# A turned order of phases in two node stages of a graph network, and the norm's scale and shift moved to VectorE in three

**Profile.** How to read it: one execution, slowest core, us unless ns; L and a number is a source line. 1 busy time by engine, 2 the same in 40 slices (tenths; PEclk the granted TensorE clock), 3 DMA queues, 4 the chain that set the end, 5 groups by cost and what they waited for, 6 DMA issues and landing times. The chain is left out here.

```text
span 4712.3 us, 74697 instructions
## 1 busy us (share of the span) xinstructions
PE 3276.4 (70%) x15619; PEld 2577.8 (55%) x15620; DVE 2572.4 (55%) x7632; ACT 1820.0 (39%) x4057; POOL 2682.4 (57%) x3428
## 2 busy tenths in 40 slices
PE   0125666666663998777899962777888867867676
PEld 0112333355553887666799961565444346656666
DVE  6965666544444433555455547655776667742222
ACT  0003444355552665444200001333555645544443
POOL 0006777677773333777677751334882057767777
PEclk9987999987776999999755556999999989986656
DMA  8907999988884998788433332775667867765554
GB/s 211 246 18 215 297 292 292 283 270 252 256 250 131 290 286 269 250 256 258 145 107 109 107 83 98 245 238 180 202 202 228 282 211 238 241 215 150 151 151 118
DMA packets 699668, 980.26 MB, mean 208 GB/s; under 512 B 76345, under 2 KB 396559, under 8 KB 697374
## 3 DMA queue, kind: packets, MB, share of 16 engines
q1 hardware_dynamic: 474566, 533.21, 36.6%
q10 hardware_dynamic: 153832, 260.30, 17.4%
q0 software_dynamic: 70976, 183.89, 13.9%
HBM read 541.25 MB, written 435.86 MB: 207 GB/s over the span
## 5 line engine op out<-in xcount | busy, mean ns | idle before, releaser
L1370 POOL TENSOR_SCALAR n_hid<-n_x,n_rs,n_nb 128x128 f32<-128x128 f32 x1176 | 510.2, 448 | 258.6 <-DVE n_nb L1362 258.3
L786 PE MATMUL l_ps<-l_m,l_hot 128*128 x1568 | 354.3, 403 | 155.7 <-DVEq L772 155.2
L2327 POOL DMA_INDIRECT l_m<-all_P,l_pay x391 | 390.1, 998 | 124.8 <-issue 90.8
L927 POOL DMA_INDIRECT n_ea<-all_ea_by_edge,n_idx x392 | 371.9, 949 | 133.6 <-issue 119.1
L1557 POOL DMA_INDIRECT gf_f<-all_feat,gf_pay x392 | 376.1, 960 | 122.5 <-issue 119.2
L1107 PE MATMUL sc_ps<-sc_q,sc_hot_t 128*128 x1568 | 321.0, 375 | 177.4 <-ACTq L1088 176.0
L1048 POOL DMA_INDIRECT sc_kv<-all_kv,sc_pay x392 | 374.4, 955 | 120.0 <-issue 117.9
L949 PE MATMUL n_ps_o<-all_wall,n_hidt 128*128 128x400 f32 (+1 forms) x782 | 328.7, 562 | 158.9 <-DVE n_o L967 158.6
L786 PEld LDWEIGHTS l_ps<-l_m,l_hot 128*128 128x128 f32 x1568 | 311.6, 297 | 198.9 <-issue 198.1
L1107 PEld LDWEIGHTS sc_ps<-sc_q,sc_hot_t 128*128 128x128 f32 x1568 | 285.9, 267 | 213.1 <-issue 211.7
L1609 PEld LDWEIGHTS gf_ps_e<-att_node_er,gf_hot_t 128*128 128x128 f32 x1568 | 354.1, 330 | 2.1 <-issue 2.0
(11 more groups left out here) (382 smaller groups left out, 7147.9 us busy)
## 6 DMA issues: line engine op xcount, KB each, us to landing
all_kv<-n_o SPq DMA_DIRECT2D x130, 396.0 KB, 3.5
all_sums<-bs_y ACTq DMA_DIRECT2D x98, 514.0 KB, 4.2
n_x<-all_x SPq DMA_DIRECT2D x196, 256.0 KB, 3.5
mlp_z<-all_turned SPq DMA_DIRECT2D x108, 256.0 KB, 4.3
all_turned<-mlp_y ACTq DMA_DIRECT2D x108, 256.0 KB, 3.9
sc_q<-all_q SPq DMA_DIRECT2D x98, 272.0 KB, 4.8
all_q<-n_o SPq DMA_DIRECT2D x130, 204.0 KB, 4.2
all_feat<-n_feat SPq DMA_DIRECT2D x98, 264.0 KB, 2.7
```

Source lines behind the costliest of these rows:

```text
L786: nc.tensor.matmul(ps[:, bass.ds(node[q], width)], hot[:, h, q, :], flat[:, bass.ds(tile[q], width)], start=False, stop=True, skip_group_c ...
L927: pool.indirect_dma_start(ea[:, r % ES, q, :], None, t["ea_by_edge"], bass.IndirectOffsetOnAxis(ap=idx[:, e:e + 1].bitcast(U32), axis=0)). ...
L1370: ins = self.nc.gpsimd.tensor_scalar(out[:, q, :], x[:, q, :], self.rs[:, s, q:q + 1], self.nb[:, s, q:q + 1], ALU.mult, ALU.add)
L2327: pool.indirect_dma_start(m[:, e % RING, :], None, t["P3"], bass.IndirectOffsetOnAxis(ap=pay[:, e:e + 1].bitcast(U32), axis=0)).then_inc(g ...
```

**Timings so far.**

- time, median of 3 (lowest to highest): 4708.55 us (4707.99 to 4708.86)
- the profiled execution's own time: 4714.05 us
- its span in the trace: 4712.3 us
- granted clock of TensorE, mean: 0.831
- busy: PE, DVE, ACT, POOL: 70%, 55%, 39%, 57%
- `after_attention`: about 1882 to 2292 us of the span
- `before_mlp`: about 3240 to 3580 us
- `after_mlp`: about 3790 to 4185 us

**Computes.**

```python
h = jnp.maximum(_layernorm(x, axis=-1), 0.0)
x = x + _L0_gnn_ref(h, edge_index, edge_weight, ...)   # attention over edges, output @ Wo.T + bo
h = jnp.maximum(_layernorm(x, axis=-1), 0.0)
x = x + _L1_gnn_ref(h, ..., src, dst)                  # feat = h @ W.T, el, er, softmax per target, sum
h = jnp.maximum(_layernorm(x, axis=-1), 0.0)
x = x + _L2_gnn_ref(h, edge_index, edge_attr_128, ...) # [h, mean of edge attributes, u] through 3 x (linear, relu, batch norm)
h = jnp.maximum(_layernorm(x, axis=-1), 0.0)
x = x + _L3_gnn_ref(h, edge_index, W, b)               # [h, mean of neighbours' h] @ W.T + b

def _layernorm(x, axis=-1, eps=1e-05):
    m = jnp.mean(x, axis=axis, keepdims=True)
    v = jnp.var(x, axis=axis, keepdims=True)
    return (x - m) / jnp.sqrt(v + eps)
```

**Modification.**

`norm.apply` is issued on VectorE in all three stages, with its own place in VectorE's order; GpSimd keeps the bias or the scaling by the degree. In `after_attention` and `after_mlp` the phases now stand in rising order of their lags on every engine but GpSimd, and the lags are larger; `after_mlp` has rings of 6 groups in place of 4. In `before_mlp` the order is kept and the new phase stands last in VectorE's step.

```diff
@@ -1362,12 +1362,12 @@
         self.nc.vector.scalar_tensor_tensor(self.nb[:, s, :], self.mv[:, s, :, 0], -1.0, self.rs[:, s, :], ALU.mult, ALU.mult
                                             ).then_inc(self.ready, 1)
 
-    def apply(self, pool, g, out, x, done):
+    def apply(self, dve, g, out, x, done):
 
         s = g % self.slots
-        pool.wait_ge(self.ready, g + 1)
+        dve.wait_ge(self.ready, g + 1)
         for q in range(Q4):
-            ins = self.nc.gpsimd.tensor_scalar(out[:, q, :], x[:, q, :], self.rs[:, s, q:q + 1], self.nb[:, s, q:q + 1], ALU.mult, ALU.add)
+            ins = self.nc.vector.tensor_scalar(out[:, q, :], x[:, q, :], self.rs[:, s, q:q + 1], self.nb[:, s, q:q + 1], ALU.mult, ALU.add)
         ins.then_inc(done, 1)
 
 
@@ -1418,7 +1418,7 @@
             def store_feat(g):
                 sp.wait_ge(f_ready, g + 1)
                 sp.dma_start(f_rows[:, g * Q4 * FEAT:(g + 1) * Q4 * FEAT], feat[:, g % B, :, :].rearrange("p q c -> p (q c)")).then_inc(f_put[g % B], 16)
-            in_turn(GROUPS, (8, store_feat), (5, store_x1), (0, load))
+            in_turn(GROUPS, (0, load), (5, store_x1), (10, store_feat))
             for s in range(B):
                 sp.wait_ge(x1_put[s], 16 * len(range(s, GROUPS, B)))
                 sp.wait_ge(f_put[s], 16 * len(range(s, GROUPS, B)))
@@ -1432,11 +1432,7 @@
                 pool.wait_ge(x_got[s], given_by(g, B))
                 nc.gpsimd.tensor_tensor(x[:, s, :, :], x[:, s, :, :], c["bo"][:, :].unsqueeze(1).broadcast_to([P, Q4, C]), ALU.add).then_inc(biased, 1)
 
-            def apply(g):
-                if g >= B:
-                    pool.wait_ge(h_ps, g - B + 1)
-                norm.apply(pool, g, hid[:, g % B, :, :], x1[:, g % B, :, :], hid_ready)
-            in_turn(GROUPS, (2, apply), (0, bias))
+            in_turn(GROUPS, (0, bias))
 
         @block.tensor
         def _(pe):
@@ -1468,7 +1464,7 @@
                     ins = nc.tensor.matmul(ps_f[:, g % D, q // 2, (q % 2) * QW:(q % 2) * QW + C + 2 * H1], hidt[:, g % D, q * P:(q + 1) * P],
                                            c["wfeat"][:, :], start=True, stop=True)
                 ins.then_inc(f_ps, 1)
-            in_turn(GROUPS, (4, features), (3, turn_hidden), (1, output), (0, turn_sums))
+            in_turn(GROUPS, (0, turn_sums), (1, output), (5, turn_hidden), (6, features))
 
         @block.vector
         def _(dve):
@@ -1482,7 +1478,12 @@
                 nc.vector.tensor_tensor(x1[:, s, :, :], tiles4(ps_y[:, :]), x[:, s, :, :], ALU.add).then_inc(x1_ready, 1)
                 dve.wait_ge(x1_ready, g + 1)
                 norm.stats(dve, g, x1[:, s, :, :])
-            in_turn(GROUPS, (1, lambda g: norm.factors(dve, g)), (0, residual))
+
+            def apply(g):
+                if g >= B:
+                    dve.wait_ge(h_ps, g - B + 1)
+                norm.apply(dve, g, hid[:, g % B, :, :], x1[:, g % B, :, :], hid_ready)
+            in_turn(GROUPS, (1, residual), (3, lambda g: norm.factors(dve, g)), (4, apply))
 
         @block.scalar
         def _(act):
@@ -1507,7 +1508,7 @@
                 nc.scalar.activation(feat[:, s, :, :].rearrange("p (b h) c -> p b h c", h=2), two[:, :, :, 0:FEAT], ACT.Copy)
                 nc.scalar.activation(node_er[:, g * Q4 * H1:(g + 1) * Q4 * H1].rearrange("p (b h c) -> p b h c", b=2, h=2),
                                      two[:, :, :, FEAT:FEAT + H1], ACT.Copy).then_inc(f_ready, 1)
-            in_turn(GROUPS, (4, take), (3, relu), (1, lambda g: norm.root(act, g)), (0, copy_sums))
+            in_turn(GROUPS, (0, copy_sums), (2, lambda g: norm.root(act, g)), (5, relu), (6, take))
 
 
 def gather_features(nc, c, t, plan, el, er, node_er):
@@ -1967,11 +1968,7 @@
                 nc.gpsimd.tensor_tensor(mean[:, g % D, :, :], ea[:, s, :, 0:C],
                                         c["rdeg"][:, g * Q4:(g + 1) * Q4].unsqueeze(2).broadcast_to([P, Q4, C]), ALU.mult).then_inc(mean_ready, 1)
 
-            def apply(g):
-                if g >= B:
-                    pool.wait_ge(h_ps, g - B + 1)
-                norm.apply(pool, g, hid[:, g % B, :, :], x2[:, g % B, :, :], hid_ready)
-            in_turn(GROUPS, (1, apply), (0, scale))
+            in_turn(GROUPS, (0, scale))
 
         @block.tensor
         def _(pe):
@@ -2017,7 +2014,12 @@
             def statistics(g):
                 dve.wait_ge(z_ready, g + 1)
                 count_columns(nc, c, g, kept_or(zres, z, g, B)).then_inc(z_used, 1)
-            in_turn(GROUPS, (5, statistics), (1, lambda g: norm.factors(dve, g)), (0, degrees), (0, moments))
+
+            def apply(g):
+                if g >= B:
+                    dve.wait_ge(h_ps, g - B + 1)
+                norm.apply(dve, g, hid[:, g % B, :, :], x2[:, g % B, :, :], hid_ready)
+            in_turn(GROUPS, (5, statistics), (1, lambda g: norm.factors(dve, g)), (0, degrees), (0, moments), (1, apply))
 
         @block.scalar
         def _(act):
@@ -2144,7 +2146,7 @@
 
     with ExitStack() as ctx:
         k_ = Kit(nc, "n5", ctx)
-        B, D = 4, 2
+        B, D = 6, 2
         norm = Norm4(nc, k_, c, B)
         z, y, hidt = k_.sb("z", [P, B, Q4 * P]), k_.sb("y", [P, D, Q4 * P]), k_.sb("hidt", [P, D, Q4 * P])
         x2, x3, x3b, hid, own_part, far_part = (k_.sb(n, [P, B, Q4, C]) for n in ("x2", "x3", "x3b", "hid", "own_part", "far_part"))
@@ -2201,7 +2203,7 @@
                     act.wait_ge(far_put[s], 16 * (g // B))
                 nc.scalar.activation(far_part[:, s, :, :].rearrange("p (b h) c -> p b h c", h=2),
                                      ps_o[:, g % D, :, :].rearrange("p b (h c) -> p b h c", h=2)[:, :, :, C:2 * C], ACT.Copy).then_inc(far_ready, 1)
-            in_turn(GROUPS, (6, take_far), (4, relu), (1, lambda g: norm.root(act, g)), (0, normalise))
+            in_turn(GROUPS, (0, normalise), (2, lambda g: norm.root(act, g)), (5, relu), (6, take_far))
 
         @block.tensor
         def _(pe):
@@ -2227,7 +2229,7 @@
                     ins = nc.tensor.matmul(ps_o[:, g % D, q // 2, (q % 2) * 2 * C:(q % 2 + 1) * 2 * C], hidt[:, g % D, q * P:(q + 1) * P],
                                            c["w3"][:, :], start=True, stop=True)
                 ins.then_inc(o_ps, 1)
-            in_turn(GROUPS, (5, linear), (4, turn_hidden), (1, turn))
+            in_turn(GROUPS, (0, turn), (5, turn_hidden), (6, linear))
 
         @block.vector
         def _(dve):
@@ -2251,7 +2253,12 @@
                 nc.vector.tensor_tensor(own_part[:, s, :, :].rearrange("p (b h) c -> p b h c", h=2),
                                         ps_o[:, g % D, :, :].rearrange("p b (h c) -> p b h c", h=2)[:, :, :, 0:C],
                                         x3b[:, s, :, :].rearrange("p (b h) c -> p b h c", h=2), ALU.add).then_inc(own_ready, 1)
-            in_turn(GROUPS, (4, own_rows_), (1, lambda g: norm.factors(dve, g)), (0, residual))
+
+            def apply(g):
+                if g >= B:
+                    dve.wait_ge(h_ps, g - B + 1)
+                norm.apply(dve, g, hid[:, g % B, :, :], x3[:, g % B, :, :], hid_ready)
+            in_turn(GROUPS, (0, residual), (2, lambda g: norm.factors(dve, g)), (3, apply), (6, own_rows_))
 
         @block.gpsimd
         def _(pool):
@@ -2262,11 +2269,7 @@
                     pool.wait_ge(own_ready, g - B + 1)
                 nc.gpsimd.tensor_tensor(x3b[:, s, :, :], x3[:, s, :, :], c["b3"][:, :].unsqueeze(1).broadcast_to([P, Q4, C]), ALU.add).then_inc(biased, 1)
 
-            def apply(g):
-                if g >= B:
-                    pool.wait_ge(h_ps, g - B + 1)
-                norm.apply(pool, g, hid[:, g % B, :, :], x3[:, g % B, :, :], hid_ready)
-            in_turn(GROUPS, (1, apply), (0, bias))
+            in_turn(GROUPS, (0, bias))
 
 
 def last_layer(nc, c, t, plan, out):
```

**Forecast.** The prediction took a loop of own rows, far copy, y, turn and residual to bound the last stage. Stage terms +230 - 57 + 5 gave about +178 us, hence 4885 us, range 4800 to 4970.

**After the run.** Change in run time: +4.1%.

The changed kernel takes 4900.34 us (median of 4, 4898.38 to 4904.52) against 4708.27 for the kernel before: 1.0409 times as long, 95% interval 1.0391 to 1.0427. The profiled execution took 4898.38 us, its span is 4896.6.

The account below looks back on a forecast made before the run.

Parts of the forecast that it names:

- The last stage: Stage `after_mlp`: a step grows from 3.85 to 6.0 us, 210 us over 98 steps, plus 20 for the clock: +230 us.
- VectorE's own work, with its waits on itself: Last stage, per step: 2.88 us busy, 0.8 for scale and shift, 0.15 for waits, given as 3.85 us.
- idle before the residual: Last stage, per step: VectorE waits out far copy 0.57, y 0.80, turn 0.66 and hand-overs, 2.15 us taken.
- for the lower clock: Last stage: TensorE idle near half of each step, so a lower clock lengthens the turn; 20 us added.
- The scale and shift: On VectorE: nearest row 0.28 us for one 128x128; four in a row overlap, estimated at 0.8 us.
- The first stage: Stage after the attention: a step falls from 4.18 to 3.6 us, saving 98 x 0.58 = 57 us.
- the ring through the root: Stage after the attention: the new order breaks this loop and closes none; the feature copy waits for TensorE alone.
- TensorE term of 3.5: First stage: TensorE's order comes to about 3.5 us a step, so the step was taken as 3.6.
- DMA term of 3.3: First stage: the DMA engines at this rate come to 3.3 us a step.
- The middle stage: Stage before the MLP: VectorE just becomes the bound at 3.25 us a step, against 3.2 before: 5 us more.
- The way to the other side: Last stage: far copy does not hold up y, step stays 3.85, kernel near 4660 us; faster was given 0.08.

**Why the prediction was right, and which of its terms were off.**

**The main cause.** The changed kernel is slower by 192 us because the turned order of the last node stage closes a ring: VectorE writes the own rows at the end of its step, ScalarE's far copy waits for them, y of the next step stands behind the far copy, and the next turn and residual wait for y. VectorE then stands idle; the stage grew by 245.5 us, from 391.5 to 637.0. With that stage alone put back as before the kernel took 4660.7 us. With the ring opened instead (the far copy one step later, and the loads ahead of the stores so that no second ring takes its place) it took 4648.1 us, with everything else of the change kept; the far copy alone gave 4818.0 and the loads alone 4908.3. That is the proof that the order, and not the scale and shift on VectorE, costs the time: put back on GpSimd in this stage alone, they won only 11 us.

**The last stage, forecast +230 us, measured +245.5.** The mechanism was the one named: VectorE does its own work and then waits out the far copy, y and the turn. Its parts, in a window of 76 full steps of the changed kernel:

| of one step, us | forecast | measured |
|---|---|---|
| VectorE's own work, with its waits on itself | 3.85 | 3.96 (293.51 busy and 7.5 idle, over 76) |
| idle before the residual | 2.15 | 2.32 (176.5 over 76) |
| idle before the own rows | 0 | 0.30 (22.5 over 76) |
| for the lower clock | 0.20 (20 us in all) | in the two idle times |
| sum | 6.20 | 6.58 |

The window, and the groups of VectorE in it that have the idle times and the scale and shift:

```profile
3800.00:4300.00 500.00, 322.31 (x1215) 253.05 (x1215) 293.51 (x1216) 158.16 (x304) 96.02 (x76) 0.76 0.42 140
```

```profile
L1370 DVE TENSOR_SCALAR n_hid<-n_x,n_rs,n_nb 128x128 f32<-128x128 f32 x304 | 84.7, 342 | 0.0
...
L2243 DVE TENSOR_TENSOR n_x<-n_ps,n_x 128x512 f32<-128x512 f32 x76 | 52.6, 692 | 176.5 <-PE n_ps L2215 129.9 <-issue 46.7
L2253 DVE TENSOR_TENSOR n_own_part<-n_ps_o,n_x3b 128x512 f32<-128x512 f32 x76 | 52.3, 689 | 22.5 <-issue 22.1
```

That the total came out within 16 us is in part luck. The scale and shift was put at 0.8 us for four and took 1.11; against that, the rest of VectorE's work with its waits was put at 3.03 and took 2.85 (and the forecast's own terms, 2.88, 0.8 and 0.15, add up to 3.83 and not 3.85). A full step grew by more than forecast, but fewer steps than the forecast's 98 go round the ring: between the first own rows and the last residual lie 91 steps, 595.8 us, 6.55 us each, which is 91 x 2.70 = 246 us over the 3.85 of before, where the forecast had 98 x 2.35.

The lower clock had been given 20 us for the turn alone. It costs more, since TensorE's linear then comes late for the own rows as well: the profile puts that idle time down to "issue", but in the timeline of the changed kernel the own rows start 0.09 us after the linear's end (4109.83 + 2.85 = 4112.68) and 0.19 after VectorE's scale and shift:

```profile
4109.83 2.85 PE L2229 MATMUL n_ps_o<-all_w,n_hidt 128*128 128x256 f32 x8
...
4111.47 1.11 DVE L1370 TENSOR_SCALAR n_hid<-n_x,n_rs,n_nb 128x128 f32<-128x128 f32 x4
4112.77 0.69 DVE L2253 TENSOR_TENSOR n_own_part<-n_ps_o,n_x3b 128x512 f32<-128x512 f32 x1 [0.19 <-issue]
```

With the ring open and a clock of 1.00 the linear's eight take 1.89 us, a step takes 3.82, and VectorE never waits there. The turn's four take 0.83 us in the mean in the ring and 0.66 with it open. Together that is 0.17 + 0.30 us a step; by my estimate the clock cost 43 us over the 91 steps. Where the turn ran at full speed in the ring, VectorE waited 2.14 us for the residual, as good as the 2.15 of the forecast (seen with the scale and shift of this stage on GpSimd, whose far copy, y and turn stand in the same ring):

```profile
4103.26 0.66 PE L2215 MATMUL n_ps<-all_ident,n_y 128*128 128x128 f32 x4 [2.17 <-ACT n_y L2190]
...
4104.02 0.69 DVE L2243 TENSOR_TENSOR n_x<-n_ps,n_x 128x512 f32<-128x512 f32 x1 [2.14 <-PE n_ps L2215]
```

**The clock.** The granted clock of this stage was 1.00 before, 0.76 with the ring and 1.00 with the ring open. TensorE had idled 2.2 us ahead of each turn in the ring, and 1.0 with it open. Single matmuls of the turn took from 272 to 477 ns in the ring: some ran at 2.4 GHz, others at 1.2. The Trainium skill (TensorE: Matmul & The Clock Gate, HAM oscillation) describes a matmul kernel whose waits for a DMA between groups of matmuls drop the array back to its lower rate again and again. The trace agrees with the going back and forth, by the 0.76 and the two speeds; the waits here are shorter ones, for ScalarE's y.

**The first stage, forecast -57 us, measured -57.1: the right size for the wrong reason.** The order did break the ring through the root, in which ScalarE's copy of the sums stood behind the root of the group before. VectorE's residual and ScalarE's root have lost their waits (before, in 340 us; then the changed kernel, over the stage):

```profile
L1482 DVE TENSOR_TENSOR n_x<-n_ps_y,n_x 128x512 f32<-128x512 f32 x77 | 53.3, 692 | 127.9 <-PE n_ps_y L1454 127.9
...
L1354 ACT ACTIVATE n_sd<-n_mv,all_eps 128x4 f32<-128x4 f32 x77 | 22.9, 297 | 181.0 <-DVE n_mv L1347 181.0
```

```profile
L1478 DVE TENSOR_TENSOR n_x<-n_ps_y,n_x 128x512 f32<-128x512 f32 x97 | 65.9, 679 | 1.3 <-PE n_ps_y L1450 0.8 <-issue 0.4
...
L1354 ACT ACTIVATE n_sd<-n_mv,all_eps 128x4 f32<-128x4 f32 x98 | 30.1, 307 | 3.8 <-DVE n_mv L1347 3.7
```

But the forecast let TensorE's order, put at about 3.5 us, bound the new step at 3.6, and put VectorE at 3.2. It is VectorE that bounds it at 3.47: its work comes to 3.45 us a group (337.84 us busy for 1467 instructions, 15 a group), in which the scale and shift takes 1.26 and not 0.8 (123.4 us over 98). With the scale and shift back on GpSimd and the new order kept, a step took 3.09 us and the kernel 40 us less, which neither the forecast's TensorE term of 3.5 nor its DMA term of 3.3 would allow. These were too long and VectorE's was too short, and the forecast of the stage was right by luck. The order alone is worth 97 us here (with its larger lags and the loads ahead of the stores, which no run separates), and the move to VectorE takes 40 back.

**The middle stage, forecast +5, measured +7.2.** The forecast had VectorE just become the bound there, once it takes over the scale and shift, at 3.25 us a step. It became the bound, busy 97% at about 3.35 us a step (256 instructions in 50 us, 17 a group, 3.32).

**All else.** The stretches whose code did not change are 11.3 us shorter in total, 0.3% of their time; no run looks into it.

**The way to the other side**, in which VectorE reaches the own rows early and the far copy holds nothing up, did not happen: the far copy waited for them 98 times of 98.

**What to carry to other kernels.**

When phases are reordered on in-order engines, follow each wait once round: an engine's late phase that another engine's early phase stands behind closes a ring, whatever the buffers allow, and its length is the sum of the members and not the largest. One step more of lag opens it; then look for the next ring at once, through the DMA queue too, since a load issued behind a store inherits what the store waits for (here the far copy one step later brought 82 us, and with the loads ahead of the stores as well 252). Move work between engines only after asking which engine will bound the stage once the order is right: in the first stage it was the one that got the work.

**What the runs showed of the hardware.**

VectorE was held up beside GpSimd's work in the first stage. The shift factor (128x4, two inputs in SBUF) takes 0.16 us alone; the view of its line in the first 300 us of that stage gives min, median and max ns, for the kernel before, the changed one, and the one with the scale and shift back on GpSimd:

```profile
L1362 DVE SCALAR_TENSOR_TENSOR n_nb<-n_mv,n_rs x72: 161/161/164, 1892.3 to 2186.1; 128x4 f32<-128x4 f32 x72
```

```profile
L1362 DVE SCALAR_TENSOR_TENSOR n_nb<-n_mv,n_rs x83: 161/165/1224, 1890.0 to 2184.8; 128x4 f32<-128x4 f32 x83
```

```profile
L1362 DVE SCALAR_TENSOR_TENSOR n_nb<-n_mv,n_rs x96: 161/1153/1657, 1888.6 to 2182.1; 128x4 f32<-128x4 f32 x96
```

In the changed kernel's timeline one of them lasts until GpSimd's bias ends (3.68 + 1.27 = 4.95 against 4.39 + 0.58 = 4.97):

```profile
2003.68 1.27 POOL L1433 TENSOR_TENSOR n_x<-n_x,all_bo 128x512 f32<-128x512 f32 x1 [2.35 <-DMA n_x<-in_x_dram]
...
2004.39 0.58 DVE L1362 SCALAR_TENSOR_TENSOR n_nb<-n_mv,n_rs 128x4 f32<-128x4 f32 x1
```

The Trainium skill (SBUF — State Buffer, SBUF: two separate sides) says that a VectorE operation with two SBUF inputs and a GpSimd operation that reads SBUF share a port pair under an exclusive lock, so that the later one blocks. These rows agree. What the wait costs where VectorE is the bound, as in the changed kernel, no run separates; with a median of 1.15 us, the kernel with GpSimd scaling still had the shorter step.
